# A graph network kernel: the first loop gathers raw rows of x and norms them in place

**Profile.** One profiled execution on the slowest core, in us unless ns is written; L12 is line 12 of the kernel. 1 busy time (PEld: TensorE's weight loads), 2 busy tenths in 40 slices (PEclk: granted clock), 3 DMA queues, 4 the chain that ended last, 5 costly groups with the idle time before them and its releaser, 6 DMA issues. The chain is left out here.

```text
span 6322.7 us, 118952 instructions
## 1 busy us (share of the span) xinstructions
PE 4939.9 (78%) x24993; PEld 3842.2 (61%) x24993; DVE 4257.8 (67%) x12483; ACT 3876.2 (61%) x10738; POOL 4534.3 (72%) x4715
## 2 busy tenths in 40 slices
PE   1677777777777688888888888867888888888886
PEld 0566656666656466666666666655666666666664
DVE  6344444444444378888888877857888888888887
ACT  4555555555555367777777777746666666666664
POOL 0777777777777477777777777747777777777774
PEclk9888888888888799999999999988999999999998
DMA  7566666666666355555555555535555555555553
GB/s 220 167 176 177 178 177 175 177 177 178 177 177 176 117 138 149 150 149 150 149 149 147 150 150 148 146 98 138 148 148 145 147 148 148 144 149 148 146 147 110
DMA packets 656656, 978.53 MB, mean 155 GB/s; under 512 B 174315, under 2 KB 505706, under 8 KB 655756
## 3 DMA queue, kind: packets, MB, share of 16 engines
q0 software_dynamic: 225072, 627.70, 38.0%
q1 hardware_dynamic: 431270, 347.99, 17.6%
HBM read 786.14 MB, written 189.07 MB: 154 GB/s over the span
## 5 line engine op out<-in xcount | busy, mean ns | idle before, releaser
L1156 POOL DMA_INDIRECT slots<-z_tab,rec x3126 | 3034.7, 971 | 960.9 <-issue 950.6
L1329 PE MATMUL pair<-slots,onehot 128*128 128x260 f32 (+1 forms) x9408 | 2681.5, 428 | 606.7 <-DMA slots<-h_tab,rec 560.3
L1329 PEld LDWEIGHTS pair<-slots,onehot 128*128 128x128 f32 x9408 | 1855.2, 209 | 1004.8 <-issue 735.2
L1189 ACT ACTIVATE onehot<-lanes,rec 128x128 f32<-128x128 f32 x4704 | 1496.2, 390 | 1364.0 <-PE pair L1329 1351.6
L1156 POOL DMA_INDIRECT slots<-h_tab,rec x1563 | 1495.8, 957 | 479.6 <-issue 472.3
L1513 DVE SCALAR_TENSOR_TENSOR acc<-pair,rec,acc 128x260 f32 (+1 forms) x2352 | 1030.5, 478 | 677.3 <-PE pair L1329 639.1
L1620 DVE TENSOR_TENSOR slots<-slots,ps_w 128x1040 f32<-128x1040 f32 x784 | 941.5, 1222 | 104.2 <-PE ps_w L1406 91.7
L1377 PE MATMUL ps_x<-w_self_neigh,er_x 128*64 128x128 f32 x6272 | 847.5, 285 | 84.0 <-ACT w_self_neigh L1201 84.0
L1192 ACT ACTIVATE onehot<-onehot,one_c 128x512 f32<-128x512 f32 x1176 | 848.6, 722 | 38.2
L1377 PEld LDWEIGHTS ps_x<-w_self_neigh,er_x 128*64 128x64 f32 x6272 | 702.5, 142 | 204.2 <-ACT w_self_neigh L1201 157.2
L1362 PE MATMUL ps_d<-ident,onehot 128*128 128x128 f32 x1568 | 263.4, 295 | 158.5 <-ACT onehot L1192 158.2
(11 more groups left out here) (224 smaller groups left out, 5558.8 us busy)
## 6 DMA issues: line engine op xcount, KB each, us to landing
z_tab<-node_z SPq DMA_DIRECT2D x396, 132.0 KB
node_in<-hin_tab SPq DMA_DIRECT2D x398, 128.0 KB
slots<-z_tab,rec POOLq DMA_INDIRECT x3126
node_lhs<-x_tab SPq DMA_DIRECT2D x200, 128.0 KB
out<-wz SPq DMA_DIRECT2D x199, 128.0 KB
node_in<-x_tab SPq DMA_DIRECT2D x198, 128.0 KB
x_tab<-node_in SPq DMA_DIRECT2D x198, 128.0 KB
hin_tab<-er_x SPq DMA_DIRECT2D x198, 128.0 KB
```

Source lines behind the costliest of these rows:

```text
L1156: pool.indirect_dma_start(slots[:, k, t, 0:width], None, table, bass.IndirectOffsetOnAxis(ap=rec[:, c, t:t + 1], axis=0),).then_inc(s["row ...
L1189: nc.scalar.activation(onehot[:, b, t, :], lanes[:, :], ACT.Abs, bias=rec_f[:, c, col:col + 1]).then_inc(s["wz0"], 1)
L1329: last = T.matmul(banks[(QUADS * c + q) % BANKS][:, 0:cols_in], onehot[:, b, t, :], slots[:, k, q * QT + t, 0:cols_in], start=(t == 0), st ...
```

**Old kernel.**

| what | us |
|---|---|
| time before, median of 3 (lowest to highest) | 6322.94 (6319.76 to 6326.38) |
| the profiled execution's own time / its span | 6324.62 / 6322.7 |
| store of the record table issued (takes 20.5 to land) | 106.07 |
| first gather of the first loop starts | 157.92 |
| last gather of the first loop ends | 2129.6 |
| last layer norm of the first loop handed on (ScalarE) | 2149.91 |
| first gather of the second loop starts | 2198.18 |
| one quad's two adds into the accumulator | 0.88 |
| one quad's four one-hots on ScalarE, both passes | 2.0 |

**Computes.**

```python
h = jnp.maximum(_layernorm(x, axis=-1), 0.0)
msgs = h[src]                                          # first layer: gather,
neigh_sum = segment_sum(msgs, dst)                     # then sum by dst
h_neigh = neigh_sum / jnp.maximum(deg, 1.0)[:, None] @ W_neigh.T
x = x + h @ W_self.T + b_self + h_neigh
h = jnp.maximum(_layernorm(x, axis=-1), 0.0)
x = x + gat_layer(gat_layer(h, W0, ...), W1, ...)      # two attention layers
```

**Patch.**

`h0_tab` is gone, with the loads of x, the norms and the stores of the first stage; the edge work there has new places in SBUF and the accumulator is cleared by ScalarE. The first loop gathers rows of x itself. For the chunk that comes next, VectorE takes the statistics of 17 tiles (16 gathered, 1 of the chunk's own nodes) between its adds, ScalarE norms each in place, and TensorE waits for the normed tiles. The one-hots of quads 2 and 3 are made by VectorE in one pass, those of quads 0 and 1 stay with ScalarE. The two attention loops are not touched.

```diff
             return nc.dram_tensor(name, shape, dt, kind="Internal").ap()
 
 
-        h0_tab = dram("h0_tab", (NPAD, D))
         z_tab = dram("z_tab", (NTAB, ROW))
...
                 weight_loads()
-                between = {1: frame_stores, 2: frame_loads, 4: pen_stores, 8: record_store}
-                for i in range(HALVES):
-                    sp.wait_ge(s_relu, HALF * i + HALF)
-                    sp.dma_start(half_of(h0_tab, i), ring[:, i % 4, :, :]).then_inc(s_h0[i % 4], 16)
-                    if 1 <= i and i + 3 < HALVES:
-                        sp.wait_ge(s_h0[(i - 1) % 4], 16 * ((i - 1) // 4) + 16)
-                        x_load(i + 3)
-                    if i in between:
-                        between[i]()
+                frame_stores()
+                frame_loads()
+                pen_stores()
+                record_store()
                 sp.wait_ge(s_xz, 4)
                 for tab in (x1_tab, hin_tab):
...
                 act.wait_ge(s_masks, 2)
-                def cleared(part):
+                for part in range(4):
                     nc.scalar.activation(accf[:, part * CUT:(part + 1) * CUT], zero_c[:, 0:1].broadcast_to([P, CUT]),
                                          ACT.Copy).then_inc(s_xz, 1)
-
-                for i in range(HALVES):
-                    t0 = i % 2 * HALF
-                    if i in (10, 12):
-                        if i == 10:
-                            act.wait_ge(s_eT, 2 * CT + 1)
-                            act.wait_ge(s_ev, EDGE_STEPS + 2)
-                            act.wait_ge(s_estore, 48)
-                            act.wait_ge(s_pen, 16 * HEADS)
-                        cleared((i - 10) // 2)
-                    act.wait_ge(s_agg, HALF * i + HALF)
-                    nc.scalar.activation(rstd[:, t0:t0 + HALF], mvg[:, t0:t0 + HALF, 1], ACT.Sqrt,
-                                         bias=eps_c[:, 0:1]).then_inc(s_std, 1)
-                    act.wait_ge(s_rs, 2 * i + 2)
-                    for j in range(HALF):
-                        nc.scalar.activation(ring[:, i % 4, j, :], ring[:, i % 4, j, :], ACT.Relu,
-                                             bias=nbias[:, t0 + j:t0 + j + 1],
-                                             scale=rstd[:, t0 + j:t0 + j + 1]).then_inc(s_relu, 1)
...
-                def half_stats(i):
-                    t0 = i % 2 * HALF
-                    dve.wait_ge(s_x[i % 4], 16 * (i // 4) + 16 + (16 if i == HALVES - 1 else 0))
-                    for j in range(HALF):
-                        V.bn_stats(stats[:, t0 + j, :], ring[:, i % 4, j, :]).then_inc(s_bn, 1)
-                    dve.wait_ge(s_bn, HALF * i + HALF)
-                    for j in range(HALF):
-                        V.bn_aggr(mvg[:, t0 + j, :], stats[:, t0 + j, :]).then_inc(s_agg, 1)
-                    dve.wait_ge(s_std, i + 1)
-                    V.reciprocal(rstd[:, t0:t0 + HALF], rstd[:, t0:t0 + HALF]).then_inc(s_rs, 1)
-                    dve.wait_ge(s_rs, 2 * i + 1)
-                    V.scalar_tensor_tensor(out=nbias[:, t0:t0 + HALF], in0=mvg[:, t0:t0 + HALF, 0], scalar=-1.0,
-                                           in1=rstd[:, t0:t0 + HALF], op0=ALU.mult, op1=ALU.mult).then_inc(s_rs, 1)
-
...
                                 sp.dma_start(self_x[0:LAST_ROWS, k, :], x[NODES - LAST_ROWS:NODES, :]).then_inc(s["self_in"][k], 16)
                             else:
                                 sp.dma_start(self_x[:, k, :], x[bass.ds(n * P, P), :]).then_inc(s["self_in"][k], 16)
-                            sp.dma_start(self_h[:, k, :], h0_tab[bass.ds(n * P, P), :]).then_inc(s["self_in"][k], 16)
...
                             if not first:
                                 act.wait_ge(s["self_mm"], n)
                             nc.scalar.activation(self_hT, ps_x[:, 0:D], ACT.Copy).then_inc(s["self_cp"], 1)
+
+                        def row_norm(n, k):
+                            act.wait_ge(s["row_agg"], NORM * n + NORM)
+                            nc.scalar.activation(rstd[:, :], mvg[:, :, 1], ACT.Sqrt,
+                                                 bias=eps_c[:, 0:1]).then_inc(s["row_std"], 1)
+                            act.wait_ge(s["row_nb"], n + 1)
+                            for t in range(CT):
+                                nc.scalar.activation(slots[:, k, t, 0:D], slots[:, k, t, 0:D], ACT.Relu,
+                                                     bias=nbias[:, t:t + 1], scale=rstd[:, t:t + 1]
+                                                     ).then_inc(s["row_relu"], 1)
+
+                        def self_norm(n, k, first):
+                            if not first:
+                                act.wait_ge(s["self_tr"], n - (SLOTS - 1))
+                            nc.scalar.activation(self_h[:, k, :], self_x[:, k, :], ACT.Relu,
+                                                 bias=nbias[:, CT:NORM], scale=rstd[:, CT:NORM]
+                                                 ).then_inc(s["row_relu"], 1)
...
-                            if ahead:
-                                if gat:
-                                    hot_copy(g2, c2, 0, nth2)
+                            if ahead and gat:
+                                hot_copy(g2, c2, 0, nth2)
                                 one_hot(g2, c2, 2, nth2)
                             if not gat:
                                 mean_copy(act, g.n + c, nth == 0)
+                                if left >= 1:
+                                    row_norm(g.n + (c + 1), slot(c + 1))
+                                    self_norm(g.n + (c + 1), slot(c + 1), nth is not None and nth + 1 < SLOTS)
                             if gat and left >= 1:
                                 weigh(g.n + c + 1)
                             if gat:
                                 elu_exp(act, g.n + c, nth == 0)
-                            if ahead:
-                                if gat:
-                                    g3, c3 = step(g, c, SLOTS)
-                                    er_raws(ga.n + c, c3, g3.i, done=MOVED * (g.n + c))
-                                    hot_copy(g2, c2, 1, nth2)
+                            if ahead and gat:
+                                g3, c3 = step(g, c, SLOTS)
+                                er_raws(ga.n + c, c3, g3.i, done=MOVED * (g.n + c))
+                                hot_copy(g2, c2, 1, nth2)
                                 one_hot(g2, c2, 3, nth2)
-                                if gat:
-                                    hot_copy(g2, c2, 2, nth2)
-                                    hot_copy(g2, c2, 3, nth2)
+                                hot_copy(g2, c2, 2, nth2)
+                                hot_copy(g2, c2, 3, nth2)
                             if not gat:
                                 norm_std(act, g.n + c)
...
                         for c in range(2):
-                            for q in range(QUADS):
+                            for q in range(QUADS if gat else 2):
...
                                 er_copy(z.n)
+                        if not gat:
+                            row_norm(0, 0)
+                            self_norm(0, 0, True)
                         if gat:
                             weigh(z.n)
...
                                 pe.wait_ge(s["scaled"], qn + 1)
                             else:
-                                pe.wait_ge(s["rows"][k], rows_in(g, c, left))
+                                if q < 2:
+                                    pe.wait_ge(s["onehot"], 2 * n + q + 1)
+                                else:
+                                    pe.wait_ge(s["hot_dve"], QT * (2 * n + q - 1))
+                                pe.sem_inc(pe_turn, 1)
+                                pe.wait_ge(s["row_relu"], NORM * n + QT * q + QT)
                             if nth is None or nth * QUADS + q >= BANKS:
                                 pe.wait_ge(s["added"], 2 * (qn - BANKS + 1))
...
-                            pe.wait_ge(s["self_in"][k], 32 * (g.use + c // SLOTS) + 32)
+                            pe.wait_ge(s["row_relu"], NORM * n + NORM)
                             if not first:
...
 
+                        def row_stats(g, c, part, left=2):
+                            k = slot(c)
+                            n = g.n + c
+                            if part == 0:
+                                dve.wait_ge(s["rows"][k], rows_in(g, c, left))
+                                for t in range(CT // 2):
+                                    V.bn_stats(stats[:, t, :], slots[:, k, t, 0:D]).then_inc(s["row_stats"], 1)
+                                return
+                            for t in range(CT // 2, CT):
+                                V.bn_stats(stats[:, t, :], slots[:, k, t, 0:D]).then_inc(s["row_stats"], 1)
+                            dve.wait_ge(s["self_in"][k], 16 * (g.use + c // SLOTS) + 16)
```

(173 more changed lines are left out.)

**Outcome.** Slower: a run takes 3.2% more time than it did.

The kernel after takes 6523.34 us (median of 4 runs, 6518.75 to 6524.76) where the one before took 6322.18 (4 runs): a ratio of 1.0316, 95% interval 1.0303 to 1.0329. It is slower, as forecast, but the time lies under the forecast range of 6560 to 6780.

A forecast was written before the change was run, and what follows sets the result against it. It took a ring between VectorE and ScalarE to bound the first loop: 88 + 54 + 97 x 24.2 = 2489 us where 2149.91 stood, 340 more. It predicted 6660 us, between 6560 and 6780.

The forecast's parts named there:

- The ring: First loop: VectorE's statistics and ScalarE's 17 norms wait on each other, neither half overlapping; 24.2 us a chunk.
- The bound before: First loop of the kernel before: GpSimd's gathers, 16 a chunk back to back, set the pace of 20.12 us.
- The first stage: Before the first gather: the passage of x goes, first gather near 88 us instead of 157.92, about 70 us saved.
- The 54 us that I put around the turns: First loop: second chunk's rows about 40 us after the first gather, and some 14 us after the 97 turns.
- VectorE's new one-hots at no cost: First loop: VectorE's new one-hots fall into the time in which ScalarE norms, and cost nothing.
- One turn of the ring, 24.2 us: First loop: one chunk's work on VectorE and ScalarE summed by rows to 24.2 us, 4.1 more than the gathers need.
- handovers and register reads: Term of one turn in the first loop: about 0.9 us, an estimate.
- The ring as one path: First loop: the order closes one ring, through VectorE's wait in x1_norm for ScalarE's square root at its chunk's end.
- The attention loops: The loops after the first: same bound as the first loop before, GpSimd's gathers, and no change.

**Why the prediction had the direction and the cause, but not the size.**

**The main cause.** The change makes the kernel 201 us slower (6523.34 against 6322.18): the first stage gives back 75 us, but the first loop takes 262 us more, because its new work stands in one ring, a circle of waits from chunk to chunk: VectorE takes 17 statistics of the next chunk, then ScalarE norms 17 tiles, and only behind those does ScalarE take the square root of the node norm, without which VectorE doesn't start the next chunk. The ring takes 22.68 us a chunk where the gathers took 20.12. Order alone shows it: with the root taken after 11 of the norms and the node norm applied after 13, and nothing else changed, the loop ran at 20.46 us a chunk and the kernel at 6310.27, 0.18% under the kernel before (interval 0.08 to 0.27%).

The Trainium skill, "PSUM — Partial Sum Buffer", section "Engine vs sequencer instructions", says that the queues of ScalarE, VectorE and GpSimd are strict FIFO. The trace agrees: the root's sums were ready at 1022.87 us, and ScalarE took it at 1025.67, behind norms that had nothing to do with it.

**The bound before: right.** I took the gathers to set the pace (20.12 us a chunk), and with the ring opened the loop came back to within 0.35 us of it.

**The first stage: right.** I put the first gather near 88 us; it came at 83.19 instead of 157.92, which gives back 75 us. The 54 us that I put around the turns, from the first gather to the first turn and behind the last, came out at 55.

**The ring: right in kind.** I said that VectorE's statistics and ScalarE's norms stand one behind the other. With 0.85 us less of norms on ScalarE a chunk took 0.78 us less; with 1.06 us less of statistics on VectorE it took 1.03 less. Both count almost one for one, which neither a full engine nor slow gathers would give.

**VectorE's new one-hots at no cost: right in the main.** With six of the eight made twice the time moved by 0.4 us, and a chunk took 0.08 us more for 1.3 us of added work.

**One turn of the ring, 24.2 us: wrong, and this is the step that failed.** It was mis-sized by 1.52 us, and 97 x 1.52 = 147 us is nearly all of the 151 us by which the loop's last node norm came earlier than I put it (2338.6 against 2489 us). The terms of the sum, in us, against one turn in the trace of the kernel after, from VectorE's node offsets at 1004.17 us to the next at 1026.34:

| term | predicted | measured |
|---|---|---|
| start of a chunk and means | 3.1 | 2.91 |
| 17 statistics, 17 aggregates, two quads' adds | 9.0 | 8.51 |
| tails and bias | 1.4 | 1.21 |
| 17 norms | 8.6 | 8.36 |
| reciprocals, offsets, root | 1.2 | 1.11 |
| handovers and register reads | 0.9 | 0.07 |
| sum | 24.2 | 22.17 |

The mean turn is 0.5 us longer than this one; the register reads at a chunk's start, 1.06 us here, are 1.50 on average, which makes up most of that. The term that was off most is the 0.9 us for handovers and register reads, a guess that no row gave: between offsets and norms, and between root and reciprocal, the trace has 0.04 and 0.03 us, and the register reads at a chunk's start lay already in the 3.1 us of the first term. This line of the kernel before, at the start of the chunk from which that term was read, has them as 1.07 us of idle time:

```profile
1006.28 0.30 DVE L873 TENSOR_SCALAR node_deg<-acc 128x1 f32 x2 [1.07 <-issue]
```

Beside that, busy times of single groups were added up end to end, though neighbouring instructions on an engine overlap by 0.07 to 0.1 us each in the rows (statistics from 1007.08 last 2.70 us, the add behind them starts at 1009.70), and some groups were a little shorter than their rows (17 aggregates 1.24 us for 1.4, two quads' adds 1.70 for 1.8).

**The ring as one path: right for the kernel after, but a second path lies close under it.** I said that VectorE's wait for the root of the node norm closes the ring, and so it does. But ScalarE and TensorE form a second branch from the node norm to the next row norms (norm, transposes, products, mean copy, root of the rows), and what it hands to VectorE lay ready only 1.49 us, on average, before VectorE took it. With VectorE's wait for the root moved into the next chunk the kernel became slower still, 6580.69 us: VectorE then picked the root up 2.9 us late, the second branch started later by as much, and VectorE had to wait for it. The change of order that helped shortens the stretch that both share.

**The attention loops: one missed by a little, and open.** I said that they don't change. The third loop took 0.1 us more in the profiled execution, but the second 10.8 us more from its first gather to that of the third. The second loop's length up to its closing block was between 2024.7 and 2040.0 us in the seven kernels profiled, with 2028.2 before, 2038.1 after, and 2024.7 where the one-hots were made twice; the reason stays open.

**What to carry to other kernels.**

Before work is moved into a loop that waits for transfers, write down the order of each engine and look for the place where one waits for another that waits for it one chunk earlier: busy shares of 75% on VectorE and 70% on ScalarE in the kernel after (904.77 and 838.28 us of 1200) hid a ring longer than the gathers. When a long batch is put on an engine, the short result that another engine waits for belongs in the middle of the batch, at the point where its input is ready, not behind it. Before a wait is moved, ask who consumes what comes after it: a second branch that is only a little shorter turns the gain into a loss.

**What the runs showed of the hardware that was not expected.**

TensorE ran at the lower of its two clock levels behind its longest wait. In the kernel after it stood idle for 6.18 us until 1005.52 us, for the node norm. From 1006.9 to 1010.0 us its granted clock was 0.54 of full speed, so nearly all of it at the lower level (the two are 1.2 and 2.4 GHz), and eight of the row matmuls took 3.34 us; from 1011.9 to 1013.5 it was 1.00, and the next eight took 1.90. So the wait was followed by slower matmuls on the branch that had 1.49 us to spare. The mean clock of the loop does not follow the length of this wait alone: it was 0.85 in the kernel after, with 6.1 us of it a chunk, and 0.79 with VectorE's wait moved, with 8.4 us, but 0.83 with the root taken among the norms, with only 3.2 us, and 0.85 in the kernel before.

VectorE's one-hots don't hold the gathers up, but a gather that starts while VectorE adds a bias to two tiles of nodes (L816, 128 x 512) is often long. These lines are from the timeline of the kernel after:

```profile
1015.87 0.68 DVE L816 TENSOR_TENSOR er_x<-er_x,bias 128x512 f32<-128x512 f32 x1
...
1016.00 1.70 POOL L1058 DMA_INDIRECT slots<-in_x,rec  x1 [0.30 <-issue]
1018.01 0.94 POOL L1058 DMA_INDIRECT slots<-in_x,rec  x1 [0.30 <-issue]
```

The gather at 1018.01 ran beside the one-hots of 1018.51 and took 0.94 us like the others; the one at 1016.00 started 0.13 us into that sum and took 1.70. Of the 847 gathers between 1000 and 2200 us, 30 took over 1.1 us, up to 1.82, and all 30 started while such a sum ran; the 40 that were running when one began took at most 0.95, and none that started beside one-hots took more than 1.08. In the kernel before the gather at 1017.75 us, which started in that sum, took 1.40. That the sum is what lengthened them was not tried: no run left it out.

The Trainium skill, "SBUF — State Buffer", section "Who interferes with whom", lists VectorE's tensor_scalar among the operations that can take the port pair it shares with GpSimd, if their operands meet certain conditions. The trace shows no such hold-up for these 128 x 128 one-hots.
